# A causal attention block on one core: one of eight query tiles transposed by DVE and DRAM instead of TensorE, and the distance bias made by ACT in place

**Profile.** How to read it: one execution, slowest core, us unless ns; L and a number is a source line. 1 busy time by engine, 2 the same in 40 slices (tenths; PEclk the granted TensorE clock), 3 DMA queues, 4 the chain that set the end, 5 groups by cost and what they waited for, 6 DMA issues and landing times.

```text
span 522.6 us, 10649 instructions
## 1 busy us (share of the span) xinstructions
PE 513.4 (98%) x3222; PEld 464.7 (89%) x3222; DVE 405.8 (78%) x1064; ACT 306.5 (59%) x657; POOL 336.8 (64%) x388
## 2 busy tenths in 40 slices
PE   8988999999999999999999999999999999999998
PEld 7777889989999889988998999988998899888897
DVE  7689787889778978978788977897897869864451
ACT  4777566656564746666665656474666556564430
POOL 3445867678667966586767866796658647872300
PEclk9999999999999999999999999999999999999999
DMA  7630100010000100000001000010000000000001
GB/s 272 124 81 1 41 22 20 3 36 25 4 16 20 40 0 20 8 33 20 20 0 37 23 2 19 20 40 0 20 0 0 21 1 1 1 2 1 1 21 61
DMA packets 8326, 14.08 MB, mean 27 GB/s; under 512 B 1008, under 2 KB 4080, under 8 KB 8176
## 3 DMA queue, kind: packets, MB, share of 16 engines
q1 hardware_dynamic: 7264, 12.75, 7.8%
q0 software_dynamic: 1040, 1.05, 1.6%
HBM read 12.75 MB, written 1.05 MB: 26 GB/s over the span
## 4 chain that ended last, share of the span: by engine, by line
PE 90%; DMA 3%; DVE 3%; ACT 2%; POOL 1%; issue 1%; DVEq 0%; ACTq 0%; SPq 0%
PE ps_u L400 17%; PE ps_u L402 17%; PE ps_u L401 17%; PE ps_t L519 12%; PE ps_s L402 8%; PE ps_s L401 8%; PE ps_s L400 8%; DMA qk_raw<-w_qk 2%; PE ps_t L402 1%; PE ps_t L401 1%; PE ps_t L400 1%; ACT work L665 1%; ACT p_t_hi L672 1%; DMA acc<-x 1%; DVE work L801 1%
## 5 line engine op out<-in xcount | busy, mean ns | idle before, releaser
L1032 POOL TENSOR_TENSOR w_ffn<-w_ffn,term 128x1088 f32<-128x1088 f32 x60 | 152.5, 2541 | 9.9 <-DVE term L871 9.9
L665 ACT ACTIVATE work<-work,neg_max 128x128 f32<-128x128 f32 (+7 forms) x128 | 98.8, 772 | 30.1 <-DVE neg_max L856 30.1
L672 ACT ACTIVATE p_t_hi<-ps_t 128x512 fp32r<-128x512 f32 (+1 forms) x192 | 86.1, 484 | 35.4 <-PE ps_t L519 34.0
L1010 POOL TENSOR_SCALAR work<-work,inv_sum 128x128 f32<-128x128 f32 (+7 forms) x128 | 106.3, 831 | 0.0
L884 DVE TENSOR_TENSOR p_t_lo<-ps_t,p_t_hi 128x512 fp32r<-128x512 f32 (+1 forms) x192 | 99.1, 544 | 9.2 <-ACT p_t_hi L672 8.6
L856 DVE CUSTOM_DVE_ANT_0 work<-ps_s,alibi 128x128 f32<-128x128 f32 (+7 forms) x128 | 96.1, 751 | 4.1 <-issue 4.1
L519 PE MATMUL ps_t<-ident,work 128*128 128x128 f32 x576 | 84.3, 273 | 3.8 <-POOL work L1010 2.4
L1009 POOL TENSOR_TENSOR pad<-entry 128x1 f32<-128x1 f32 x128 | 27.1, 211 | 92.2 <-DVE inv_sum L878 91.0
L519 PEld LDWEIGHTS ps_t<-ident,work 128*128 128x128 f32 x576 | 68.7, 140 | 11.3 <-POOL work L1010 3.3
L400 PE MATMUL ps_u<-p_t_hi,v_hi 128*128 128x512 f32 x192 | 69.5, 362 | 0.0
L400 PE MATMUL ps_s<-qk_hi 128*128 128x256 f32 (+2 forms) x192 | 67.0, 349 | 0.0
(11 more groups left out here) (125 smaller groups left out, 1161.3 us busy)
## 6 DMA issues: line engine op xcount, KB each, us to landing
qk_raw<-w_qk SPq DMA_DIRECT2D x16, 256.0 KB, 2.6
w_ffn<-idx SPq DMA_DIRECT2D x1, 2176.0 KB, 10.6
v_raw<-w_v SPq DMA_DIRECT2D x8, 256.0 KB, 2.5
o_raw<-w_o SPq DMA_DIRECT2D x8, 256.0 KB, 2.5
acc<-b_out POOLq DMA_DIRECT2D x1, 1024.0 KB, 18.2
out<-acc SPq DMA_DIRECT2D x8, 128.0 KB, 1.7
acc<-x SPq DMA_DIRECT2D x2, 256.0 KB, 3.0
acc<-x SPq DMA_DIRECT2D x1, 512.0 KB, 5.5
```

The costliest lines, as they stand in the source:

```text
L665: act.activation(slot(i), slot(i), ACT.Exp, bias=neg_max[:, col:col + 1], scale=-1.0, accum_out=row_sum[:, col:col + 1]).then_inc(exp_done, 1)
L672: act.activation(p_rows(0, i, g), ps_t[:, room, 0:len(turned(i, g)) * P].rearrange("p (j q) -> p j q", q=P), ACT.Copy).then_inc(p_hi, 1)
L1010: pool.tensor_scalar(slot(i % NT), slot(i % NT), inv_sum[:, col:col + 1], 1.0, ALU.mult, ALU.mult).then_inc(normed, 1)
L1032: pool.tensor_tensor(piece, piece, term[:, :], ALU.add).then_inc(term_added, 1)
```

**Starting point.**

- time, median of 3 runs: 523.14 us (523.12 to 523.77)
- the profiled execution's own time: 524.43 us
- its span in the profile: 522.6 us
- PE busy: 513.4 us, 98%, 3,222 matmuls
- DVE busy: 405.8 us, 78%
- POOL busy: 336.8 us, 64%
- ACT busy: 306.5 us, 59%
- chain that ended last: PE 90%, DMA 3%, DVE 3%, ACT 2%
- transposes (L519) in that chain: 12%

**Computes.**

```python
xn = layernorm(x)                                  # x: 1 x 1024 x 256, float32
q, k, v = split(xn @ qkv_w + qkv_b)                # 16 heads of 128
base = where(j <= i, -(i - j), -inf)
scores = einsum("bhid,bhjd->bhij", q, k) + slopes[:, None, None] * base   # slopes[h] = 1 / 2 ** (h / 2)
ctx = einsum("bhij,bhjd->bhid", softmax(scores), v)
attn = ctx @ out_w + out_b
gate, up = xn @ lut[gate_idx].T, xn @ lut[up_idx].T          # tables of 16 entries, 688 rows
out = x + attn + (silu(gate) * up) @ lut[down_idx].T
```

**Change tried.** Tile 4 of each head (640 scores) is no longer transposed by TensorE. At step 6 DVE transposes it in 32 x 32 blocks into a tile in SBUF, four DMAs write this to DRAM by bands of 32 partitions, and one reads it back with the blocks in their places. At step 2 of the next head ACT and DVE write its high and low part from SBUF. The distance bias, which DVE made from the distances and a slope, is halved in place by ACT, since the slope of a head is half of that of two heads ago. The rows of the transposed scores are laid out anew, with no zeros, so the scores of tile 0 and the products with v of the last block of either half are 128 columns wide, not 256. The units, the terms and the weight splits are put at other steps.

```diff
@@ -41,17 +41,24 @@
-QK_W_AT = 4
+QK_W_AT = 6
 V_W_AT = 2
-O_W_AT = 6
+O_W_AT = 5
 ALIBI_AT = 3
-SUM_AT = 1
+SUM_AT = 1, 2, 4, 7
 FFN_LO_AT = {3: 0, 4: 1, 6: 2, 7: 3}
 LAG = 3
-GROUPS = [-(-(i + 1) // 4) for i in range(NT)]
+BLOCKS_AT = 6
+PLACED_HI_AT = 2
+PLACED_LO_AT = 2
+B32 = 32
+BANDS = P // B32
+PLACED = 4
+BAND = (PLACED + 1) * B32
+GROUPS = [-(-(i + 1) // 4) if i != PLACED else 0 for i in range(NT)]
 GROUPS_BEFORE = [sum(GROUPS[:i]) for i in range(NT + 1)]
@@ -61,10 +68,9 @@
-PT_TIGHT, PT_ROW = 384, HALF
-PT_HALF0 = 3 * PT_TIGHT + HALF
-PT_WIDE = 2 * PT_HALF0
-PT_COLS = PT_WIDE + 4 * PT_ROW
+PT_ROW = HALF
+PT_BACK = HALF + P
+PT_COLS = (NT + 1) * PT_ROW
@@ -81,14 +87,14 @@
     if half == 0:
-        return PT_HALF0 + j * PT_TIGHT
-    return PT_WIDE + j * PT_ROW if j < 4 else (j - 4) * PT_TIGHT
+        return NT * PT_ROW - j * PT_BACK
+    return j * PT_ROW
...
-    return min(max(0, j - 4 * half) * P, 2 * P)
+    return max(0, j - 4 * half) * P
@@ -98,34 +104,43 @@
     FIRST: [
-        (("q1", -1), ("k1", 1), ("nq0", 2), ("v0", 3), ("nk0", 4), ("v1", 4), ("v2", 6), ("pv0", 7)),
-        (("q1", 0), ("k1", 1), ("v3", 2), ("_pv1-", 4), ("_pv1", 4), ("nq0", 6), ("nk0", 6), ("pv0", 7)),
+        (("q1", -1), ("k1", 1), ("nq0", 2), ("v0", 3), ("v1", 4), ("nk0", 5), ("pv0", 7), ("v2", 7)),
+        (("v3", 0), ("q1", 1), ("k1", 2), ("_pv1-", 3), ("_pv1", 4), ("nk0", 5), ("nq0", 6),
+         ("pv0", 7)),
     ],
     STEADY: [
-        (("q1", 0), ("_out0", 0), ("k1", 1), ("_out1", 1), ("nq0", 2), ("_pv1-", 3), ("_pv1", 4),
-         ("v0", 5), ("v1", 6), ("nk0", 6), ("pv0", 7), ("v2", 7)),
-        (("k1", 0), ("q1", 0), ("v3", 1), ("_out2", 1), ("_out3", 2), ("_pv1-", 4), ("_pv1", 4),
-         ("nk0", 6), ("nq0", 6), ("pv0", 7)),
+        (("q1", 0), ("k1", 0), ("_out0", 1), ("_out1", 2), ("nq0", 3), ("_pv1-", 4), ("_pv1", 4),
+         ("nk0", 5), ("v0", 5), ("v1", 6), ("v2", 6), ("pv0", 7)),
+        (("k1", 0), ("q1", 0), ("_out2", 1), ("v3", 2), ("_out3", 2), ("_pv1-", 4), ("_pv1", 4),
+         ("nq0", 5), ("nk0", 6), ("pv0", 7)),
     ],
     LAST: [
-        (("q1", 0), ("k1", 1), ("_out0", 2), ("nq0", 2), ("_out1", 3), ("_pv1-", 3), ("_pv1", 3),
-         ("v0", 3), ("v1", 5), ("nk0", 6), ("v2", 7), ("pv0", 7)),
-        (("k1", 0), ("_out2", 0), ("q1", 1), ("_out3", 2), ("v3", 3), ("_pv1-", 5), ("_pv1", 5), ("pv0", 7)),
+        (("k1", 0), ("_out0", 1), ("q1", 1), ("_out1", 2), ("nq0", 2), ("_pv1-", 4), ("_pv1", 4),
+         ("nk0", 5), ("v0", 5), ("v1", 6), ("v2", 7), ("pv0", 7)),
+        (("k1", 0), ("q1", 2), ("_out2", 3), ("v3", 4), ("_out3", 4), ("_pv1-", 5), ("_pv1", 6),
+         ("pv0", 7)),
     ],
...
-TAIL = (("turn", 5), ("gate_up", 0), ("out", 0), ("out", 1), ("turn", 6), ("gate_up", 1), ("turn", 7),
+TAIL = (("turn", 5), ("placed", PLACED), ("gate_up", 0), ("out", 0), ("out", 1), ("turn", 6), ("gate_up", 1), ("turn", 7),
         ("gate_up", 2), ("pv", 1), ("gate_up", 3), ("out", 2), ("gate_up", 4), ("gate_up", 5),
...
+TERM_FIRST_AT = 2, 3, 6, 7
+TERM_SECOND_AT = 1, 2, 4, 7
+TERM_AT = 1, 2, 4, 7
+TERM_LATE_AT = 0, 3, 4, 7
 def term_at(kind, p, i):
-    if kind == FIRST and p == 0:
-        return {1: 0, 3: 1, 5: 2, 7: 3}.get(i)
-    early = (kind, p) in ((FIRST, 1), (LAST, 0))
-    return {1 if early else 0: 0, 2: 1, 4: 2, 7: 3}.get(i)
+    if kind == FIRST:
+        at = TERM_SECOND_AT if p else TERM_FIRST_AT
+    else:
+        at = TERM_LATE_AT if (kind, p) == (LAST, 0) else TERM_AT
+    return at.index(i) if i in at else None
...
@@ -239,6 +257,8 @@
+        scratch = nc.dram_tensor("scratch", (BANDS, B32, BANDS, BAND), F32).ap()
         block = ctx.enter_context(nc.Block())
@@ -251,18 +271,31 @@
-            return range(4 * g, min(4 * g + 4, i + 1))
+            return range(4 * g, min(4 * g + 4, i + 1)) if i >= 4 else range(i, -1, -1)
...
-            half, js = i // 4, turned(i, g)
-            at, step = pt_at(half, js[0]), (PT_ROW if half and g == 0 else PT_TIGHT)
-            q = (i % 4) * P
-            if step == PT_ROW:
-                rows = p_t[part][:, at:at + 4 * step].rearrange("p (j q) -> p j q", q=step)
-                return rows[:, 0:len(js), q:q + P]
-            rows = p_t[part][:, at + q:at + q + len(js) * step].rearrange("p (j q) -> p j q", q=step)
-            return rows[:, :, 0:P]
+            js, q = turned(i, g), (i % 4) * P
+            if i >= 4:
+                at = pt_at(1, js[0]) + q
+                rows = p_t[part][:, at:at + len(js) * PT_ROW].rearrange("p (j q) -> p j q", q=PT_ROW)
+                return rows[:, :, 0:P]
+            end = pt_at(0, 0) + q + P
+            rows = p_t[part][:, end - len(js) * PT_BACK:end].rearrange("p (j q) -> p j q", q=PT_BACK)
+            return rows[:, :, PT_BACK - P:]
+        def placed_raw():
+            return raw[:, :].rearrange("p (a j c) -> p j a c", a=BANDS, c=B32)
+        def placed_rows(part):
+            rows = p_t[part][:, 0:(PLACED + 1) * PT_ROW].rearrange("p (j q) -> p j q", q=PT_ROW)
+            return rows[:, :, 0:P].rearrange("p j (a c) -> p j a c", c=B32)
+        def head_no(n, p):
+            return 2 * n + p
@@ -368,10 +401,22 @@
+            def move(n, p):
+                sp.wait_ge(blocks_turned, head_no(n, p) + 1)
+                for a in range(BANDS):
+                    sp.dma_start(scratch[:, :, a, :].rearrange("b p x -> p b x"),
+                                 blocks[a * B32:(a + 1) * B32, :, :, :].rearrange("p b j c -> p b (j c)")
+                                 ).then_inc(blocks_out, 16)
+                sp.wait_ge(blocks_out, n * (32 * BANDS) + (p + 1) * (16 * BANDS))
+                sp.dma_start(raw[:, :], scratch[:, :, :, :].rearrange("b p a x -> (b p) (a x)")).then_inc(blocks_back, 16)
             def refill(n, to_the_end):
...
                 sp.dma_start(qk_raw[:, :, :], w_qk[n * 2 + 3]).then_inc(qk_landed, 16)
+                move(n, 0)
                 if not to_the_end:
@@ -379,6 +424,7 @@
                     sp.dma_start(qk_raw[:, :, :], w_qk[n * 2 + 4]).then_inc(qk_landed, 16)
+                move(n, 1)
                 sp.wait_ge(o_w_hi, n + 1)
@@ -386,6 +432,8 @@
             refill(PAIRS - 2, True)
+            move(PAIRS - 1, 0)
+            move(PAIRS - 1, 1)
             out_t = out.rearrange("(t p) h -> p t h", p=P)
...
@@ -500,15 +550,16 @@
                 banks, per = banks_of(i)
-                wide = max(per, 2 * P)
                 for b in range(banks):
-                    last = three(ps_s[:, i % 2, b * HALF:b * HALF + wide],
+                    last = three(ps_s[:, i % 2, b * HALF:b * HALF + per],
                                  both(qk, slice(None), p, 0, slice(i * P, i * P + P)),
-                                 both(qk, slice(None), p, 1, slice(b * per, b * per + wide)), True, True)
+                                 both(qk, slice(None), p, 1, slice(b * per, b * per + per)), True, True)
                 last.then_inc(scores_done, 1)
...
+                if i == PLACED:
+                    return
                 pe.wait_ge(normed, tile_no(n, p, i - NT if back else i) + 1)
...
@@ -673,7 +727,18 @@
-            act.wait_ge(cleared, 1)
+            def make_alibi(n, p, parity):
+                second = isinstance(n, int) and n == 0 and p == 1
+                if second:
+                    act.wait_ge(made, 4)
+                act.activation(alibi[:, parity, :], alibi[:, 0 if second else parity, :], ACT.Copy,
+                               scale=2.0 ** -0.5 if second else 0.5).then_inc(alibi_ready, 1)
+            def place_hi(n, p):
+                act.wait_ge(blocks_back, n * 32 + p * 16 + 16)
+                act.activation(placed_rows(0), placed_raw(), ACT.Copy).then_inc(placed_hi, 1)
@@ -685,6 +750,8 @@
                             p_hi_of(n, p, t, i < LAG)
+                        if i == PLACED_HI_AT and not (kind == FIRST and p == 0):
+                            place_hi(n, p - 1)
                         for name, step in units_of(kind, p):
@@ -694,6 +761,8 @@
                                            ACT.Copy).then_inc(codes_ready, 1)
+                        if i == ALIBI_AT and not (kind == LAST and p == 1):
+                            make_alibi(n, p + 1, 1 - p)
                         if i == QK_W_AT and kind != LAST:
...
@@ -808,11 +879,6 @@
-            zero0, zero1 = pt_at(0, 3) + 2 * P, pt_at(1, 7) + 2 * P
-            for part in range(2):
-                dve.memset(p_t[part][:, zero0:zero0 + P].bitcast(F32), 0.0)
-                last = dve.memset(p_t[part][:, zero1:zero1 + P].bitcast(F32), 0.0)
-            last.then_inc(cleared, 1)
             statistics(0)
@@ -829,25 +895,22 @@
-            def make_alibi(n, p, parity):
-                dve.tensor_scalar(alibi[:, parity, :], distance[:, :], column(slope, n, p), None,
-                                  ALU.mult).then_inc(alibi_ready, 1)
             dve.wait_ge(bias_ready, 1)
...
             lo_of(0, 0, "k0", 1, 2)
```

(56 more changed lines are left out.)

**Estimate beforehand.** TensorE was taken to bound the kernel: 523.1 us less 8.8 for transposes and 0.8 for narrowed matmuls, plus 1.5 for new waits, gives 515.0 us. The range was 511 to 529 us.

**After the run.** New time over old: 0.9897, so faster.

The changed kernel takes 518.32 us (median of 6, 517.38 to 519.32) beside 523.40 us for the kernel before in the same sessions: a ratio of 0.9897, with a 95% interval of 0.9885 to 0.9908. That is 1% faster, about 5 us. The forecast was 515.0 us.

A forecast was written before the change was run, and what follows sets the result against it.

The forecast's parts named there:

- TensorE sets the pace: In the pair of heads from 215 to 275 us TensorE is busy 60.00 of 60 us, so work taken off it shortens the kernel.
- 80 transposes: Five of 36 TensorE transposes removed in each head, at 0.11 us each: 8.8 us saved.
- The narrowed matmuls: Nine matmuls of each head, 144 in all, go from 256 to 128 columns: 0 to 1.4 us saved.
- The strongest way to the other side: The 144 narrowed matmuls take 0.22 us instead of 0.12, costing 14.4 us: 528.7 us; chance of slower overall 0.26.
- The bias: DVE loses the bias operation, 0.774 us per head, within a DVE load forecast to stay level.
- The trip through DRAM: The tile's trip has the rest of a head's last two steps and two of the next; hidden except at the end.
- a wait behind the last tile: At the end, ACT's and DVE's queues must wait for the last tile's DRAM trip; shares 1.5 us with other new waits.
- The waits: DVE's load stays level in a shorter head, so some new waits, plus one at the end: 1.5 us for both.
- the main term: The 80 transposes taken off TensorE at 0.11 us each: 8.8 us saved.

**Why the prediction was right, and what it mis-sized.**

**TensorE sets the pace: right, and the main cause of the result.** The prediction took the kernel to be bound by TensorE and 80 transposes to be worth 0.11 us each, 8.8 us. TensorE's work, as the sum of undisturbed distances between its starts, fell by 9.9 us, from 507.6 to 497.7. Making 80 other transposes twice in the changed kernel, with nothing else touched, cost 7.3 us (525.7 us). The kernel is faster because this work is gone.

**The narrowed matmuls: right.** They were given 0 to 1.4 us, by the transpose as the nearest row. By the undisturbed distances, 0.112 us beside 0.1195, the 144 save 1.1 us. By the period of the loop with the clash gone they save 1.4 us: a pair of heads with ten transposes and 18 wide matmuls fewer is 1.27 us shorter, and ten times 0.11 of it is the transposes'. No run isolates them. The strongest way to the other side, that they would run longer (0.22 us), did not happen. That the weight load limits them is argued, not tried: the first one behind a wide matmul takes 0.06 us, the ones that follow 0.11. The Trainium skill, "TensorE: Matmul & The Clock Gate", section "LDWEIGHTS (loading the stationary operand)", gives a load as the number of weight columns over 1.2 in ns; for 128 that is an estimate of 107 ns. By that rule, the trace agrees: 0.11 us from start to start.

**The bias: right that it is off the path.** Halving it on DVE again left the time at 518.9 us beside 518.3, with intervals that overlap, though it then took DVE 1.95 us a head. The executions at the full granted clock took 518.2 and 518.3 us beside 517.4 to 517.6, so it may cost some 0.7 us.

**The trip through DRAM: right in the loop, wrong at the end.** The prediction held it hidden but for a wait behind the last tile. ACT had no idle time ahead of the high part in any head, and no such wait shows at the end: from 450 us on TensorE waited 0.8 us less than before.

**The waits: the step that was mis-sized.** The prediction held DVE's load level, with the low part of the placed tile at 0.82 us, and gave 1.5 us for all new waits. It priced that operation by DVE's addition of the bias to scores of the same width, which reads one operand from PSUM, and looked at no engine beside it. The new one reads both operands from SBUF, and when it begins, POOL is in the middle of a sum that also reads SBUF. It took 1.74 us in a steady head, ending 0.7 us behind POOL's sum, and POOL's next operation, of a single column, took 0.77 us instead of 0.19 because it in turn stood behind DVE. POOL then scaled the next tile late, and TensorE waited 0.17 us in each steady head. In the first pair the low part, ready too late, held TensorE for 1.95 us (1.14 us with POOL's sum cut, so 0.8 us of it is the clash's), and in the profiled execution the granted clock then stood at 1.2 GHz for 3.4 us, which cost 1.6 us more. New waits came to 4.4 us in that execution, not 1.5. Three of the six executions kept the full clock, and there an estimate is 2.8 us, the 4.4 less the 1.6.

That this clash is what gave part of the gain away is shown by three runs. With POOL's sum of that moment cut to one column, the low part took 0.82 us and the kernel 513.7 us. With the low part cut to 32 columns it still took 1.11 us in a steady head, since it had to wait for the sum, but POOL, which made its sums in full, got away at once, and the kernel took 513.9 us. With memsets of 2.1 us in place of the sum, which keep POOL nearly as busy but read nothing, the low part took 0.82 us and the kernel 513.3 us. By the ratios to the kernel before, 0.9808, 0.9808 and 0.9803 beside 0.9897, all three lie 4.7 to 4.9 us below the changed kernel and about 10 us below the one before, which is all of the 9.9 us of TensorE's work. Against the three executions of the changed kernel at the full clock, 517.5 us, it is about 4 us; the rest is the low clock. The Trainium skill, "SBUF — State Buffer", section "Who interferes with whom", says that a DVE instruction with two SBUF inputs contends with a GpSimd instruction (POOL here) that reads SBUF and not with one that only writes it, that the ports the two engines share are an exclusive lock, and that issue order decides which of them blocks. These runs agree: 0.82 us beside memsets, and beside the sum a low part of 32 columns that takes 1.11 us and ends 0.05 us behind it.

In the traces, taking the sum away gave back 2.3 us in the loop, 2.3 us in the first pair (1.6 of it the clock) and 0.8 us in the last pair. All waiting then came to 9.7 us, 1.0 less than before the change, so the clash accounts for all that the waiting grew by. Of the last pair's waiting 2.5 us stay without the clash, beside 0.7 before the change; whether the new lists of units there or something else makes them wasn't tried. Nor is there a kernel here with the clash gone and all work kept that is faster: moving the sums behind the low part cured the clash, but DVE's next look-up then waited for the one buffer of the term, 36 us in all, TensorE had 2.6 us of idle time in the loop where it had none, and the kernel took 523.5 us.

The time of 518.3 us lies within the range, which was wide (511 to 529 us), and 3.3 us above the 515.0 named: 5.1 us were gained where 8.1 were forecast. The direction and the main term were right; the term for new waits was a third of what it came to.

**What to carry to other kernels.**

When work moves from a saturated engine to DVE, price the DVE operation by where its operands lie, not by its width alone, and look up what POOL does at that moment: an elementwise operation on two SBUF tensors next to a POOL operation that reads SBUF holds up both. What hurts need not be the longer operation itself but the small one behind it, if that leads to the saturated engine. When a schedule is mended for this, follow every buffer that the moved operation frees, or the cure makes a longer wait than the fault.

**What the hardware showed beyond the expectations.**

- An operation of DVE on 32 columns took 1.11 us beside a running POOL sum, and one of POOL on a single column 0.77 us beside a running DVE operation, instead of 0.19. Neither length is work alone: each ends 0.05 us behind the other engine's operation. A halving in place of 1,024 columns on DVE took 1.95 us on average, and 2.45 us where it began 0.65 us into one of POOL's sums; the kernel before needed 0.774 us for a product of that width.
- TensorE's clock fell in one execution behind an idle time of 1.95 us and stayed at full in another behind one of 1.9 us. The windows of the latter, the run with the transposes given back:

```profile
47.80:55.00 7.20, 6.75 (x38) 6.13 (x39) 4.58 (x14) 2.78 (x6) 5.96 (x8) 1.00 0.10 36
```

The six times of the changed kernel form two groups. The three of 519.0 to 519.3 us had a mean granted clock of 0.996 or 0.997, the three of 517.4 to 517.6 us one of 1.000. The distance, 1.6 us, is what the low clock cost in the trace. The run with the transposes given back splits in the same way, five at the low clock from 525.9 us up and five at the full clock up to 525.6 us. In the kernels where the wait in the first pair was 1.9 us or more, 10 of 20 executions showed the low clock; in those where it was 1.1 to 1.3 us, none of 22 fell below 0.999. So the length of that wait seems to bear on it, but doesn't decide it alone.
